# An MLP on one-hot inputs: the output's four quarters stored at once from four partitions

### What does this kernel compute?

```python
def _bn(x, g, b, m, v):
    return g * (x - m) * jax.lax.rsqrt(v + EPS) + b
oh = jax.nn.one_hot(z, C, dtype=jnp.float32).reshape(B, N * C)   # 4096 x 2304
x = jax.nn.relu(_bn(oh @ w1.T + b1, g1, be1, m1, v1))            # 512 features
x = jax.nn.relu(_bn(x @ w2.T + b2, g2, be2, m2, v2))             # 256 features
for i in range(2):
    r = x
    h = jax.nn.relu(_bn(x @ rw1[i].T + rb1[i], rg1[i], ...))
    h = _bn(h @ rw2[i].T + rb2[i], rg2[i], ...)
    x = jax.nn.relu(h + r)
return (x @ wout.T + bout).reshape(-1)                           # 4096 numbers
```

### What was edited?

One store by SP writes the four quarters from four partitions. ACT evicts 65 partitions of the PSUM bank in one instruction (rows 0, 32 and 64 are wanted), DVE the row on partition 96. `bout` is loaded to all partitions. DVE makes `base_w`, the last quarter's `minus_x` weighted with `minus_wout` and summed over the two feature blocks; TensorE adds it with one product with ones, in place of two with `minus_wout`. The order of the output's products changes with it.

```diff
--- before.py
+++ after.py
@@ -65,6 +65,8 @@
 
 
 Y_ROW = 32
+LAST_ROW = 3 * Y_ROW
+EARLY_ROWS = 2 * Y_ROW + 1
 
 
 BN_COLS = M1 + M2 + BLOCKS * 2 * M2
@@ -104,7 +106,7 @@
         cats = sb("cats", [P, CGROUPS])
         vectors = sb("vectors", [P, 5, BN_COLS])
         wout = sb("wout", [P, M2])
-        bout_sb = sb("bout_sb", [1, 1])
+        bout_sb = sb("bout_sb", [P, 1])
         bn_scale = sb("bn_scale", [P, BN_COLS])
         bn_shift = sb("bn_shift", [P, BN_COLS])
         bn_tmp = sb("bn_tmp", [P, 4, BN_COLS])
@@ -126,7 +128,9 @@
         minus_wout = sb("minus_wout", [P, M2])
         minus_x = sb("minus_x", [P, M2, quarter])
         clipped = sb("clipped", [P, M2, quarter])
-        y_row = sb("y_row", [1, TB])
+        base_part = sb("base_part", [P, quarter])
+        base_w = sb("base_w", [P, quarter])
+        y_rows = sb("y_rows", [P, quarter])
         cat_first = sb("cat_first", [P, CGROUPS], I32)
 
         fc1_ps = [psum(f"fc1_ps{m}") for m in range(M1)]
@@ -164,6 +168,7 @@
         presum_ready = [sem(f"presum{i}_ready") for i in range(BLOCKS)]
         minus_wout_ready = sem("minus_wout_ready")
         minus_x_ready = sem("minus_x_ready")
+        base_step = sem("base_step")
         clipped_ready = sem("clipped_ready")
         y_summed = sem("y_summed")
         y_early_ready = sem("y_early_ready")
@@ -199,13 +204,15 @@
                     load_z_wide(1 + Z_WIDE_BEHIND.index(i))
             sp.dma_start(vectors[:, :, :], bn_vectors).then_inc(vectors_in, 16)
             sp.dma_start(wout[:, :], wout_t).then_inc(wout_in, 16)
-            sp.dma_start(bout_sb[:, :], bout).then_inc(bout_in, 16)
+            sp.dma_start(bout_sb[:, :], bout[0, :].partition_broadcast(P)).then_inc(bout_in, 16)
             sp.dma_start(dense_w[:, :, :], dense_t).then_inc(dense_in, 16)
 
             sp.wait_ge(y_late_ready, 1)
-            sp.dma_start(y[:, quarters[3]], y_row[:, quarters[3]]).then_inc(y_stored, 16)
-
-            sp.wait_ge(y_stored, 16 * 2)
+            sp.wait_ge(y_early_ready, 1)
+            sp.dma_start(y[0, :].rearrange("(q b) -> q b", b=quarter),
+                         y_rows[:LAST_ROW + 1:Y_ROW, :]).then_inc(y_stored, 16)
+
+            sp.wait_ge(y_stored, 16)
 
         def gpsimd_program(pool):
 
@@ -301,9 +308,10 @@
                                                 stop=(k == k_chunks - 1))
                     last.then_inc(summed, 1)
 
-            def y_product(q, weights, rows, m, first=False, last=False):
-                return nc.tensor.matmul(y_out[q], weights[:, m:m + 1], rows, start=first, stop=last)
-
+            def y_product(q, weights, rows, first=False, last=False):
+                return nc.tensor.matmul(y_out[q], weights, rows, start=first, stop=last)
+
+            one_column = nc.const_aps.tensor(1.0, [P, 1], F32)
             one_w = nc.const_aps.tensor(1.0, [P, P], BF16)
             one_rows = nc.const_aps.tensor(1.0, [P, TB], BF16)
             for _ in range(WARM_UP):
@@ -342,20 +350,20 @@
                                second_summed[end])
 
             pe.wait_ge(wout_in, 16)
-            pe.wait_ge(minus_wout_ready, 1)
-            pe.wait_ge(minus_x_ready, M2)
-            for m in range(M2):
-
-                pe.wait_ge(x_ready[BLOCKS], M2 + m + 1)
-                for q in range(3):
-                    y_product(q, wout, x[BLOCKS][:, m, quarters[q]], m, m == 0, m == M2 - 1)
-                last = y_product(3, minus_wout, minus_x[:, m, :], m, first=(m == 0))
+            pe.wait_ge(base_step, 2)
+            pe.wait_ge(x_ready[BLOCKS], M2 + 1)
+            for q in range(3):
+                y_product(q, wout[:, 0:1], x[BLOCKS][:, 0, quarters[q]], first=True)
+            y_product(3, one_column, base_w[:, :], first=True)
+
+            pe.wait_ge(x_ready[BLOCKS], 2 * M2)
+            for q in range(3):
+                last = y_product(q, wout[:, 1:2], x[BLOCKS][:, 1, quarters[q]], last=True)
             last.then_inc(y_summed, 1)
-            for m in range(M2):
-
-                pe.wait_ge(clipped_ready, m + 1)
-                last = y_product(3, wout, clipped[:, m, :], m, last=(m == M2 - 1))
-            last.then_inc(y_summed, 1)
+            pe.wait_ge(clipped_ready, 1)
+            y_product(3, wout[:, 0:1], clipped[:, 0, :])
+            pe.wait_ge(clipped_ready, 2)
+            y_product(3, wout[:, 1:2], clipped[:, 1, :], last=True).then_inc(y_summed, 1)
 
         def scalar_program(act):
             def norm_relu(out, sums, col):
@@ -408,13 +416,9 @@
 
             act.wait_ge(bout_in, 16)
             act.wait_ge(y_summed, 1)
-            for q in (1, 2):
-                nc.scalar.activation(y_row[:, quarters[q]], y_out[q], ACT.Identity,
-                                     bias=bout_sb[:, 0:1]).then_inc(y_early_ready, 1)
-
-            act.wait_ge(y_early_ready, 3)
-            early = slice(0, half + quarter)
-            act.dma_start(y[:, early], y_row[:, early]).then_inc(y_stored, 16)
+            nc.scalar.activation(y_rows[:EARLY_ROWS, :], fc1_ps[2][:EARLY_ROWS, :quarter],
+                                 ACT.Identity, bias=bout_sb[:EARLY_ROWS, 0:1]
+                                 ).then_inc(y_early_ready, 1)
 
         def vector_program(dve):
             def make_first_onehot():
@@ -523,6 +527,15 @@
                                                 ).then_inc(minus_x_ready, 1)
 
 
+                    dve.wait_ge(minus_wout_ready, 1)
+                    dve.wait_ge(minus_x_ready, M2)
+                    nc.vector.tensor_scalar(base_part[:, :], minus_x[:, 0, :], minus_wout[:, 0:1],
+                                            None, ALU.mult).then_inc(base_step, 1)
+                    dve.wait_ge(base_step, 1)
+                    nc.vector.scalar_tensor_tensor(base_w[:, :], minus_x[:, 1, :],
+                                                   minus_wout[:, 1:2], base_part[:, :],
+                                                   ALU.mult, ALU.add).then_inc(base_step, 1)
+
             dve.wait_ge(minus_x_ready, M2)
             cols, sums = tail_parts[-1]
             for m in range(M2):
@@ -533,11 +546,9 @@
                                                bn_scale[:, col:col + 1], minus_x[:, m, :],
                                                ALU.mult, ALU.max).then_inc(clipped_ready, 1)
             dve.wait_ge(bout_in, 16)
-            dve.wait_ge(y_summed, 1)
-            nc.vector.tensor_scalar(y_row[:, quarters[0]], y_out[0], bout_sb[:, 0:1], None,
-                                    ALU.add).then_inc(y_early_ready, 1)
             dve.wait_ge(y_summed, 2)
-            nc.vector.tensor_scalar(y_row[:, quarters[3]], y_out[3], bout_sb[:, 0:1], None,
+            last_row = slice(LAST_ROW, LAST_ROW + 1)
+            nc.vector.tensor_scalar(y_rows[last_row, :], y_out[3], bout_sb[last_row, 0:1], None,
                                     ALU.add).then_inc(y_late_ready, 1)
 
         sync_program(nc.sync)
```

### What does the profiler show before the change?

How to read it: one execution, slowest core, us unless ns; L and a number is a source line. 1 busy time by engine, 2 the same in 40 slices (tenths; PEclk the granted TensorE clock), 3 DMA queues, 4 the chain that set the end, 5 groups by cost and what they waited for, 6 DMA issues and landing times.

```text
span 62.5 us, 786 instructions; the slowest of 8 cores (61.7 to 62.5 us)
## 1 busy us (share of the span) xinstructions
PE 59.7 (96%) x280; PEld 48.5 (78%) x280; DVE 29.2 (47%) x72; ACT 27.0 (43%) x52; POOL 1.2 (2%) x8
## 2 busy tenths in 40 slices
PE   5999999999999999999999999999999999999980
PEld 1157888888888888888888888888888888888950
DVE  3469899936999699977000000000000054401871
ACT  5427355207564599010000445415066624853851
POOL 6100000000000000000000000000000000000000
DMA  0599999999999997210000000000000000000000
GB/s 0 105 226 227 257 302 220 295 354 289 289 282 348 363 387 298 110 55 18 0 0 0 0 0 0 0 0 0 0 0 10 0 0 0 0 0 0 0 0 1
DMA packets 3353, 6.93 MB, mean 111 GB/s; under 512 B 644, under 2 KB 646, under 8 KB 3222
## 3 DMA queue, kind: packets, MB, share of 16 engines
q1 hardware_dynamic: 3348, 6.89, 37.4%
q10 hardware_dynamic: 2, 0.00, 0.0%
HBM read 6.89 MB, written 0.00 MB: 110 GB/s over the span
## 4 chain that ended last, share of the span: by engine, by line
PE 91%; DMA 3%; ACT 1%; issue 1%; DVE 0%; ACTq 0%
PE fc_ps L225 54%; PE fc_ps L286 14%; PE even_ps L286 11%; PE odd_ps L286 6%; DMA z_rows<-z_t 3%; PE fc_ps L230 2%; PE odd_ps L298 1%; PE fc_ps L298 1%; ACT y_row L412 1%; PE fc_ps L305 1%; PE even_ps L316 1%; PE odd_ps L313 1%; DVE z_exact L490 0%; ACTq L410 0%
## 5 line engine op out<-in xcount | busy, mean ns | idle before, releaser
L225 PE MATMUL fc_ps<-onehot,w_hi 128*128 128x512 f32 x72 | 22.0, 401 | 0.0
L225 PE MATMUL fc_ps<-onehot,w_lo 128*128 128x512 f32 x72 | 21.8, 398 | 0.0
L225 PEld LDWEIGHTS fc_ps<-onehot,w_hi 128*128 128x128 f32 x72 | 13.9, 194 | 3.1
L225 PEld LDWEIGHTS fc_ps<-onehot,w_lo 128*128 128x128 f32 x72 | 13.8, 192 | 3.1
L444 DVE TENSOR_TENSOR w_lo<-w_raw,w_hi 128x512 fp32r<-128x512 f32 (+2 forms) x23 | 12.7, 569 | 2.6 <-ACT w_hi L376 2.2
L512 DVE SCALAR_TENSOR_TENSOR presum<-even_ps,bn_scale,x 128x256 f32<-128x256 f32 x4 | 1.8, 484 | 24.6 <-PE even_ps L286 24.6
L376 ACT ACTIVATE w_hi<-w_raw 128x512 fp32r<-128x512 f32 x15 | 9.5, 633 | 7.4 <-DMA w_raw<-w_t 7.1
L362 ACT ACTIVATE h<-fc_ps,bn_shift,bn_scale 128x512 f32<-128x512 f32 x4 | 3.1, 779 | 9.2 <-PE fc_ps L225 9.2
L436 DVE TENSOR_SCALAR onehot<-z_wide,cats 128x512 fp32r<-128x512 int32 x12 | 5.7, 479 | 0.1
L405 ACT ACTIVATE x<-presum,bn_shift 128x256 f32<-128x256 f32 (+1 forms) x8 | 3.5, 480 | 3.2 <-DVE presum L512 3.2
L372 ACT ACTIVATE w_hi<-w_raw 128x128 fp32r<-128x128 f32 (+1 forms) x8 | 2.4, 353 | 3.5 <-DMA w_raw<-w_t 3.5
(11 more groups left out here) (58 smaller groups left out, 34.4 us busy)
## 6 DMA issues: line engine op xcount, KB each, us to landing
w_raw<-w_t SPq DMA_DIRECT2D x18, 256.0 KB, 9.3
dense_w<-dense_t SPq DMA_DIRECT2D x1, 1536.0 KB, 12.1
z_wide<-z_t SPq DMA_DIRECT2D x2, 256.0 KB, 9.0
vectors<-bn_vectors SPq DMA_DIRECT2D x1, 35.0 KB, 9.8
z_rows<-z_t SPq DMA_DIRECT2D x1, 32.0 KB, 2.1
wout<-wout_t SPq DMA_DIRECT2D x1, 1.0 KB, 9.3
bout_sb<-bout SPq DMA_DIRECT2D x1, 0.0 KB
y<-y_row SPq DMA_DIRECT2D x1, 0.5 KB
```

The source lines that it names most:

```text
L225: return nc.tensor.matmul(fc1_ps[m][:, :], w[:, k, cols], onehot[:, k % SLOTS, :], start=first, stop=last)
```

### How long did it take before?

| | before |
|---|---|
| time, median of 3 runs | 63.89 us (63.41 to 64.38) |
| the profiled execution's own time | 63.78 us |
| its span, slowest core | 62.5 us (cores: 61.7 to 62.5) |
| granted TensorE clock, all cores | 1.000 |
| PE busy | 59.7 us (96%) |
| DVE busy, ACT busy | 29.2 us, 27.0 us |
| PE in the chain that ended last | 91% |

### Did it help?

New time over old: 1.0081, so slower.

| | before | after |
|---|---|---|
| time, median of 14 runs each | 63.84 us (63.41 to 65.21) | 64.26 us (63.87 to 64.85) |
| ratio to before | 1 | 1.0081, 95% interval 1.0053 to 1.0109 |
| span of the profiled execution, slowest core | 62.5 us | 62.7 us |
| its own time less that span | 63.78 - 62.5 = 1.3 us | 64.30 - 62.7 = 1.6 us |

A forecast was written before the change was run, and what follows sets the result against it. The prediction took TensorE to bound the kernel, with the change acting only in the tail: 0.18 us from an earlier last eviction plus 0.19 us from a faster store issue, 0.37 us in all, giving 63.5 us, range 63.0 to 64.1.

The forecast's parts named there:

- What bounds the kernel, and where the change acts: Whole kernel: TensorE bounds it, with 91% of the span on PE until near 60.7 us; the change acts only in the tail behind.
- ACT's second eviction leaves the path and the last row decides: Tail: ACT keeps one eviction of about 0.36 us and falls out, so the last row, evicted by DVE, decides.
- The last row is ready 0.18 us earlier: Tail: last products end near 60.55 us instead of 60.67, so the eviction ends near 60.93 rather than 61.11.
- The issue then goes from 0.46 to 0.27 us: Last store: SP's issue of 0.27 us replaces ACT's of 0.46, a gain of 0.19 us.
- What follows the issue: Behind the last store's issue: no change counted, if four rows from four partitions land as fast as a single row.
- the condition: Last store: the 0.37 us gain holds if four rows from four partitions are issued and land as fast as one.
- the opposite case: Last store: four rows issue and land slower by about 0.7 us, and nothing is stored early; that gives 64.2 us.
- Its example for many small rows: Load of `wout`, with many small rows: issued in 0.98 us, cited for four rows making the store slower to issue.
- The wider bias load costs SP up to 0.55 us and is hidden: SP ahead of `dense_w`: up to 0.55 us more issue (0.98 against 0.43), hidden because `dense_w` is needed only at 38.91.
- Nothing outside the span changes: Behind the span's end: the prediction names no term there; its sum of 0.37 us covers only eviction and store issue.

### Why was the prediction wrong?

The forecast was 63.5 us, 0.37 us faster than before (range 63.0 to 64.1); measured were 64.26 us and a ratio of 1.0081, outside the range and on the other side. The main cause is the store: one DMA of four rows on four partitions takes SP 0.64 us to issue instead of 0.27, and from the start of the issue to the end of the span it takes 1.69 us where the old pair of one-row stores took 1.32. Put into the old kernel alone, with the bias it needs, such a store made it 1.2% slower and the stretch from the first output product to the end 3.28 us long, against 2.80 us with the same single store taken from one partition. The second cause lies behind the last recorded instruction: 0.20 us more passes there, since ACT's program became shorter. Point by point:

- **What bounds the kernel, and where the change acts: right.** TensorE's layers took the same time; all that moved inside the span lies behind them.
- **ACT's second eviction leaves the path and the last row decides: right.** One eviction of 65 partitions took 0.36 us, and the chain then runs through DVE's eviction.
- **The last row is ready 0.18 us earlier: right mechanism, 0.12 us in size.** From the first output product to SP's issue it was 1.51 us before and 1.39 after (mean of 8 cores). The first clipped product does run beside the others, the second waits for DVE, and the last product ended as early as forecast, 0.89 us behind the first instead of 1.05. But the eviction began 0.10 us behind it (60.56 to 60.66), where the forecast left 0.02.
- **"The issue then goes from 0.46 to 0.27 us": the step that failed.** It took SP's figure for one row for a store of four; the issue went to 0.64 us instead. What follows the issue was put at no change, and failed too: from the end of the last issue to the end of the span it was 0.83 us before, when ACT's one row was last, 0.95 with all in one row stored by SP, and 1.05 with four rows. The forecast had named the condition, that four rows are issued and land as fast as one, and had the opposite case at 64.2 us, but its range ended at 64.1. That this case's 64.2 lies so near 64.26 is in part luck: its 0.7 us stood for issue and landing alone, where the store of four rows cost 0.48 us more than that of one, and 0.20 us of what was measured lies where it didn't look. Its example for many small rows, the load of `wout` issued in 0.98 us, was issued in 0.43 us by the changed kernel on the profiled core. The trace of before holds DMAs that were issued slower than 0.27 us, the wide ones among them, and not one store of several rows to take 0.27 from. With 0.12 us won ahead of SP's issue and 0.37 lost from its start on, the stretch from first output product to the end grew by 0.25 us.
- **The wider bias load costs SP up to 0.55 us and is hidden: mostly borne out.** Its issue took 0.61 us in the mean of the cores where the narrow one's took 0.38, and the dense weights landed in time. Alone it left that stretch at 2.84 against 2.83 us; its measured ratio of 1.0042 (1.0010 to 1.0075) came with a longer slowest core that no row explains.
- **Nothing outside the span changes: an unspoken step, and wrong.** The sum stopped at the last recorded instruction. There 0.20 us more came to lie (1.52 us against 1.31 to 1.33). The change makes ACT's program shorter, and a fetch of 8 KB of instructions moved from 0.5 to 1.3 us behind the end of the span. With a single wait moved from ACT's program to TensorE's, and nothing else touched, the old kernel did the same: fetch at 1.3 us, 1.52 us outside the span, 0.54% slower (0.14 to 0.93). With three idle waits added to ACT's program the changed kernel had 1.32 us outside the span again, but the fetch then ran into the store, and the span ended 0.37 us later, so nothing was won. That the length of ACT's program sets the 0.20 us is shown; that it does so by the place of the fetch is not.

The sum by what was measured: -0.12 us to SP's issue, +0.37 from its start to the span's end, +0.20 outside, together 0.45 us slower, where the ratio gives 0.52 (0.34 to 0.70). The residual's weighting on DVE had no part in the loss: alone it measured 1.0016 (0.9980 to 1.0052), and it moved the stretch to the end by 0.02 us.

### What carries over to other kernels?

Take the price of a DMA from one of the same shape, issued by the same engine: at the end of a kernel, rows on a few partitions can cost more to issue than the evictions saved by leaving them there, and the evictions here put them on one partition for nothing. Where a gain is a few tenths of a us, compare the measured time with the span too, and look where the last instruction fetch comes: one wait less in ACT's program put 0.2 us more outside the span here.

### What did the runs show of the hardware?

- **Rows on few partitions are dear to issue, and not in order of their number.** At the end of the kernel SP issued one row of 512 B or 2 KB in 0.27 us and four rows in 0.65; ACT issued one row in 0.46 to 0.50 us and three rows in 1.16 to 1.31. The bias load to all 128 partitions took SP 0.43 to 0.80 us in the changed kernel, in a busy stretch where the load to one partition had taken 0.33 to 0.45. The Trainium skill, "DMA: Bandwidth & Descriptors", section "Why a DMA increments its semaphore by 16 and not by 1", says that the issuing sequencer itself writes the part of the 16 increments that no engine posts. A single row leaves it the most of them to write, and was the cheapest here, so this doesn't explain the price of four; no run here does.
- **The length of ACT's program set 0.2 us.** The fetch of 8 KB on queue 14 came 0.5 us behind the span's end with ACT's full program, 1.3 us behind it with one that was one to two instructions shorter, and 1.2 us ahead of it when three waits were added to the changed kernel. With the full program it followed ACT's last instruction (by 1.3 us, and by 1.15 us with the added waits), with a shorter one the end of the span. The time outside the span was 1.31 to 1.33 us in the mean with the full program and 1.47 to 1.53 with a shorter one, though single executions of the latter had as little as 1.27. The Trainium skill, "Runtime: NRT & Kernel Launch", section "Instruction fetch mechanics", says that instructions are refilled in blocks of 16 KiB and that crossing a block's boundary is mostly hidden. The profile of before has two instruction packets on queue 8 with 0.03 MB, which agrees in size, but queue 14 moved one of 8 KB more. Whether that one is such a crossing no row shows; if it is, it wasn't hidden here, as the kernel before with one wait less on ACT had 1.52 us outside the span instead of 1.31, and the measurement decides. Why the late place costs 0.2 us, and what exactly runs behind the span, no run here shows.
